# Fused attention and FFN layer on one core: transposes of the maxima beside the second burst of the heads' outputs, and the output projection split one product to three

## What was changed

Two things move, and no arithmetic changes. `transpose_max(w + 1)` goes behind `scores(w, 3)`, directly ahead of `attend_rest(w - 1)`; ScalarE's `empty_mT(w + 1)` goes behind `exps(w, 3)` to match. In `project_o`, each of the two parts has four products (two token blocks `q`, two chunks `c`): the first piece now has one of them and the second piece three, where it was two and two. The first piece waits for the first chunk of `ynT` alone; the wait for the second chunk stands ahead of the products that read it, behind the next score.

```diff
@@ ScalarE, in the stage
                     if last_n and g > 1:
                         h_hi(g - 2, g - 2, 0, MB)
+                    exps(w, 3)
                     if w + 1 < W:
                         empty_mT(w + 1)
-                    exps(w, 3)
                     if w:
                         empty_y(w - 1)
@@ TensorE, project_o
-                    pe.wait_ge(ynT_out, (n + 1) * 2)
-                project(half, v, ynT, w_o, o_full)
+                    pe.wait_ge(ynT_out, n * 2 + 1)
+                for q in range(2):
+                    tb = 2 * v + q
+                    for c in range(KC):
+                        if half is None or half == (0 if (q, c) == (0, 0) else 1):
+                            if c == 1:
+                                pe.wait_ge(ynT_out, (n + 1) * 2)
+                            m = pe.matmul(ps[:, MB, C * q:C * q + C], ynT[:, c, P * tb:P * tb + P], w_o[:, c, :],
+                                          start=c == 0, stop=c == KC - 1)
+                if half != 0:
+                    m.then_inc(o_full, 1)
@@ TensorE, in the stage
                     if more:
                         scores_max(w + 2, 0)
+                    scores(w, 3)
                     if w + 1 < W:
                         transpose_max(w + 1)
-                    scores(w, 3)
                     if w:
                         attend_rest(w - 1)
```

## What the kernel has to compute

```python
q, k, v = (einsum('btc,hcd->bhtd', x, W) + b for W, b in ((Wq, bq), (Wk, bk), (Wv, bv)))
scores = einsum('bhtd,bhsd->bhts', q, k) * D ** -0.5
probs = softmax(scores + causal, axis=-1)              # causal: upper triangle is the lowest float
y = einsum('bhts,bhsd->bhtd', probs, v)                # heads joined: (8, 512, 256)
x = layernorm(x + y @ Wo + bo)
gate = silu((x @ fp8(gate_w)) * gate_scale)
up = (x @ fp8(up_w)) * up_scale
x = layernorm(x + ((gate * up) @ fp8(down_w)) * down_scale)   # 768 inner features
```

## Where the time went without the edit

| | |
|---|---|
| median of the timed runs | 570.0 us |
| the profiled execution, its own time | 571.63 us |
| its span in the trace | 569.9 us |
| granted clock of TensorE, mean | 0.979 |
| TensorE matmuls busy | 536.9 us (94%) |
| VectorE busy | 455.2 us (80%) |
| ScalarE busy | 317.7 us (56%) |
| GpSimd busy | 229.6 us (40%) |
| 153.6 to 200.6 us (four stages): TensorE, VectorE, ScalarE busy | 46.66, 39.95, 30.88 of 47.00 us |

### Its profile

How to read it: one execution, slowest core, us unless ns; L and a number is a source line. 1 busy time by engine, 2 the same in 40 slices (tenths; PEclk the granted TensorE clock), 3 DMA queues, 4 the chain that set the end, 5 groups by cost and what they waited for, 6 DMA issues and landing times.

```text
span 569.9 us, 10675 instructions
## 1 busy us (share of the span) xinstructions
PE 536.9 (94%) x3919; PEld 356.7 (63%) x3921; DVE 455.2 (80%) x808; ACT 317.7 (56%) x579; POOL 229.6 (40%) x251
## 2 busy tenths in 40 slices
PE   8787899999999999999999999997899999999992
PEld 4444365565656656556565665553478888888892
DVE  6887388788888789788888889877647889898875
ACT  3146467676576665766667666663844544445440
POOL 5015143334533534344444353332335544455542
PEclk9899799999999999999999999997999999999997
DMA  4967565746546477545754554600000011110012
GB/s 154 268 168 273 142 185 154 199 165 173 162 150 156 151 209 198 169 119 170 185 161 152 122 187 133 158 15 2 2 0 1 2 38 38 37 39 8 30 38 74
DMA packets 61516, 68.19 MB, mean 120 GB/s; under 512 B 6296, under 2 KB 55832, under 8 KB 61464
## 3 DMA queue, kind: packets, MB, share of 16 engines
q1 hardware_dynamic: 60632, 66.59, 40.4%
q10 hardware_dynamic: 832, 0.92, 0.5%
HBM read 37.62 MB, written 29.61 MB: 118 GB/s over the span
## 4 chain that ended last, share of the span: by engine, by line
PE 83%; DMA 5%; DVE 3%; issue 3%; SPq 2%; ACT 2%; POOL 1%; POOLq 0%; DVEq 0%; ACTq 0%
PE ps L1098 16%; PE ps L961 12%; PE ps L953 12%; PE ps L859 9%; PE ps L867 9%; PE ps L1107 7%; PE ps L934 7%; PE ps L935 4%; PE ps L897 2%; DMA m_scratch<-mrow 2%; PE ps L908 1%; PE ps L979 1%; PE ps L990 1%; DVE nmax L613 1%; DMA q_st<-zero_rows 1%
## 5 line engine op out<-in xcount | busy, mean ns | idle before, releaser
L613 DVE TENSOR_REDUCE nmax<-ps 128x2 f32<-128x1024 f32 (+1 forms) x192 | 197.0, 1041 | 62.4 <-PE ps L935 62.1
L446 ACT ACTIVATE probs<-ps 128x512 f32<-128x512 f32 x320 | 183.9, 596 | 82.7 <-PE ps L953 81.6
L370 POOL TENSOR_SCALAR_AFFINE_SELECT probs<-probs 128x512 f32<-128x512 f32 x128 | 90.7, 722 | 217.8 <-ACT probs L446 217.8
L953 PE MATMUL ps<-q_st,k_st 98*128 98x384 bf16 (+3 forms) x512 | 123.3, 304 | 8.1 <-DMA q_st<-m_scratch 4.5
L397 POOL TENSOR_TENSOR f_l<-f_full,f_h 128x512 fp32r<-128x512 f32 x48 | 63.5, 1324 | 73.6 <-ACT f_h L529 73.6
L934 PE MATMUL ps<-k_st,q_st 98*128 98x256 bf16 (+2 forms) x384 | 82.3, 275 | 5.4 <-DMA k_st<-k_scratch 3.2
L935 PE MATMUL ps<-k_st,q_st 124*128 124x128 bf16 x512 | 84.2, 221 | 0.0
L961 PE MATMUL ps<-probs,v_st 128*32 128x512 f32 (+3 forms) x1024 | 83.5, 444 | 0.2
L953 PEld LDWEIGHTS ps<-q_st,k_st 98*128 98x128 bf16 x512 | 44.3, 98 | 51.5 <-issue 26.0
L524 ACT ACTIVATE sgate<-ps,s_gate 128x512 f32<-128x512 f32 x48 | 32.8, 685 | 60.0 <-PE ps L1098 60.0
L935 PEld LDWEIGHTS ps<-k_st,q_st 124*128 124x128 bf16 x512 | 46.1, 98 | 19.2 <-DVE nmax L613 13.4
(11 more groups left out here) (96 smaller groups left out, 827.7 us busy)
## 6 DMA issues: line engine op xcount, KB each, us to landing
q_st<-q_scratch SPq DMA_DIRECT2D x32, 384.0 KB
k_st<-k_scratch SPq DMA_DIRECT2D x32, 384.0 KB
q_scratch<-part SPq DMA_DIRECT2D x16, 384.0 KB, 3.7
k_scratch<-part SPq DMA_DIRECT2D x16, 384.0 KB, 2.8
xT<-in_attn_xT SPq DMA_DIRECT2D x8, 512.0 KB, 3.8
q_scratch<-part SPq DMA_DIRECT2D x16, 256.0 KB, 3.9
resid<-in_attn_x SPq DMA_DIRECT2D x8, 512.0 KB, 3.8
k_scratch<-part SPq DMA_DIRECT2D x15, 256.0 KB, 2.1
```

The lines of the kernel that those rows point to most:

```text
L370: pool.affine_select(out=blocks, in_=blocks, compare_op=ALU.is_ge, fill=0.0, base=0, pattern=[*pattern, [1, P]], channel_multiplier=-1).th ...
L446: act.activation(probs[:, u, :], ps[:, u % 2, :], ACT.Exp, scale=SCALE).then_inc(exp_done, 1)
L613: dve.tensor_reduce(nmax[:, i, heads[0]:heads[-1] + 1], src, AX.X, ALU.max, negate=True).then_inc(max_taken, 1)
L953: m = pe.matmul(ps[:, u % 2, c0:c0 + T - P * j], k_st[0:RP, g, h, P * j:P * j + P], q_st[0:RP, g, h, P * j:T], start=True, stop=True)
```

## On the chip

The kernel now needs 1.4% less time.

The changed kernel took 562.51 us (median of five runs, 561.78 to 563.61), against 570.0 us before (median of five, 569.36 to 571.98). The ratio on record is 0.9858, with a 95% interval of 0.9841 to 0.9875: 8.1 us less, between 7.1 and 9.1. The two medians differ by 7.5 us, inside that interval.

The account below looks back on a forecast made before the run. The prediction took TensorE's instruction order to set the pace in the attention stages. Its terms summed as 570.0 - 7.8 + 0.5 + 1.0 + 0.6 = 564.3 us, with a range of 562.0 to 567.5 us.

Parts of the forecast that it names:

- gross gain of 7.8: Whole kernel: 5.5 us from the transposes of the maxima in 29 stages plus 2.3 us from the output projection's waits.
- 2.1 us of losses: Taken off the saving: 0.5 us in the opening stages, 1.0 us at sequence boundaries, 0.6 us in the last sequence.
- switch of the weights' width: TensorE, attention stages: each change between 128-column and 32-column weights costs about 0.10 us; two of four go, 0.19 us a stage.
- let every stage keep its saving: Attention stages: 0.19 us saved in each of 29 stages, 5.5 us; the first stages up to 59 us hang on a DMA.
- The 7 us that the prediction saw VectorE have to spare: Four attention stages of 47.00 us: TensorE's matmuls busy 46.66 us, VectorE and ScalarE with 7 us and more to spare.
- The wait of the output projection: Output projection: seven waits for the copy of the second chunk, 2.3 us in all, nearly all covered by other work.
- 0.5 us at the opening: Opening stages: maxima leave ScalarE about 0.6 us later, in a chain ending in a DMA TensorE waits for; 0.5 us lost.
- 1.0 us at the sequence boundaries: Sequence boundaries: the next stack's load is queued behind the later maxima; 1.0 us allowed as loss.
- a last sequence in which the saving might not count: Last sequence: TensorE has gaps there, so 0.6 us of the saving may not count.
- The strongest way to the other side: Most stages: delayed maxima make loads late, about 0.3 us in 30 stages, ending near 572 us; chance of slower 0.06.

## Afterwards

### Why the prediction was right in its direction and mechanism, and too small

The main cause of the gain: in the attention stages TensorE's order is the limit, and the change took 1.12 us out of it in each of seven sequences, 7.8 us, half by each of its two parts. In the traces, the four sequences in the middle took 183.27 us instead of 187.74. With the transposes moved alone the kernel was 3.8 us faster (0.55 us a sequence in the trace), with the uneven pieces alone 3.0 us (0.56 us a sequence in the trace). The measured gain was 8.1 us, from 7.1 to 9.1; the prediction had 5.7, from a gross gain of 7.8 less 2.1 us of losses.

- **The switch of the weights' width was rightly read.** The prediction took 0.10 us for each change between 128-column and 32-column weights, from two distances of score units in one stage, and had two of four vanish. Padding the transposes to 128 columns, in their old place, took the same switches away in another manner: the distance from the last plain score to the heads' outputs fell from 0.63 to 0.43 us and the kernel from 570.6 to 566.75. The Trainium skill, in "TensorEngine Tiling (Array Packing)", "Key Properties", says that a change of the tiling mode drains TensorE. A change of width did cost time in these traces (0.09 to 0.10 us more on either side of the 32-column transposes than with wide ones); none shows the draining itself.
- **Its size was more than predicted, at the spot.** Beside the heads' outputs the transposes save 0.25 us a stage (from 0.63 to 0.38 us) and not 0.19, because not only their switches but their own time goes: the outputs start 0.01 us behind them.
- **And it was less, over a sequence.** The prediction let every stage keep its saving. Four stages save 1.0 us, but with the transposes moved alone a sequence is only 0.55 us shorter. Nearly all that is given back stands in one place of a stage, between the sixth and the seventh score unit, where the second projection's first piece lies: with the transposes moved alone that distance is 1.42 us instead of 1.14 in the stages with `g == 3` (V), 1.22 instead of 1.14 with `g == 1` (output), 1.23 instead of 1.13 in half of those with `g == 0`, and unchanged with `g == 2` (both q and k). The V stages so become 0.04 us longer than before. In these TensorE now comes to the piece before VectorE has emptied the piece's bank. In the changed kernel, too, its weight load waits, and all the V pieces together wait 2.5 us in seven sequences, while before no V piece is listed as waiting for VectorE. The timeline of all engines after, in one such stage (168.46 and 169.88 are the sixth and seventh score unit):

```profile
167.21 0.64 POOL L370 TENSOR_SCALAR_AFFINE_SELECT probs<-probs 128x512 f32<-128x512 f32 x1 [2.20 <-ACT probs L446]
...
167.46 0.79 DVE L586 SCALAR_TENSOR_TENSOR q_d<-qb,qa 128x384 f32<-128x384 fp8e4 x1
...
168.18 0.68 DVE L636 TENSOR_TENSOR v_st<-ps,b_v 128x512 f32<-128x512 f32 x1
...
168.46 0.38 PE L964 MATMUL ps<-q_st,k_st 98*128 98x384 bf16 x2
...
168.91 0.73 PEld L867 LDWEIGHTS ps<-w_v,xT 128*128 128x128 f32 x4 [0.35 <-DVE v_st L636]
168.91 1.13 PE L867 MATMUL ps<-w_v,xT 128*128 128x256 f32 x4
...
169.88 0.38 PE L964 MATMUL ps<-q_st,k_st 98*128 98x384 bf16 x2
```

  And the same stage before:

```profile
171.74 0.55 DVE L586 SCALAR_TENSOR_TENSOR q_d<-qb,qa 128x384 f32<-128x384 fp8e4 x1
171.74 1.03 POOL L370 TENSOR_SCALAR_AFFINE_SELECT probs<-probs 128x512 f32<-128x512 f32 x1 [2.47 <-ACT probs L446]
172.20 0.68 DVE L636 TENSOR_TENSOR v_st<-ps,b_v 128x512 f32<-128x512 f32 x1
...
172.97 0.38 PE L953 MATMUL ps<-q_st,k_st 98*128 98x384 bf16 x2
...
173.19 1.08 PE L867 MATMUL ps<-w_v,xT 128*128 128x256 f32 x4
...
174.11 0.38 PE L953 MATMUL ps<-q_st,k_st 98*128 98x384 bf16 x2
```

  Before, VectorE empties the V bank by 172.88 us and the piece begins at 173.19: 0.3 us of slack. The 7 us that the prediction saw VectorE have to spare in four stages are a sum; at this bank it has no more than that. After, the bank is empty at 168.86 and the load begins at 168.91; without the wait the piece would have come a score unit (0.22 us) behind 168.46, at 168.68. So 0.23 us are given back there at once, and the same in each of the seven V stages. With the fourth score and its exponential ahead, GpSimd's mask now starts 0.25 us before VectorE's operation instead of together with it, and VectorE's takes 0.79 us instead of 0.55, while GpSimd's takes 0.64 instead of 1.03: the one that comes second is held up. With the padded transposes in their old place the mask started 0.20 us ahead, and VectorE's operation took 0.85 us. The Trainium skill, in "SBUF — State Buffer", "SBUF: two separate sides", has VectorE operations with two inputs in SBUF and GpSimd share ports that one holds for a whole instruction. This pair agrees in that only the one that comes second takes longer; it ends 0.48 us behind the end of the first before (GpSimd) and 0.40 us after (VectorE), less than the 0.64 and 0.55 us that they take when first, so it is not held up for the whole of the other's time. That VectorE's longer time comes from the mask was not tried by itself.
- **The wait of the output projection was sized by the wrong number.** The prediction took the idle time that the trace lists for it, 0.34 us seven times, 2.3 us. The trace counts idle time only from the end of the listed 0.38 us of the score unit, which costs the order 0.22; from there to the next product it is 191.94 - 191.44 = 0.50 us, and the pieces themselves run 0.07 us faster in their new order: 0.57 us in that part of the stage, and 0.56 us for a whole sequence with the pieces changed alone, 3.9 us in seven.
- **The step that failed for the sum was the deduction of 2.1 us.** The prediction took off 0.5 us at the opening, 1.0 us at the sequence boundaries, because the maxima leave ScalarE 0.6 us later, and 0.6 us for a last sequence in which the saving might not count. With nothing but that later copy the kernel before took 571.18 us, a ratio of 1.0008 (0.9994 to 1.0022), and its four middle sequences took 187.74 us as before. Why the boundaries don't feel it is seen in the queue, here before (timeline, the DMA queue of SyncE):

```profile
169.72 0.39 SPq L257 DMA_DIRECT2D xT<-in_attn_xT  x1
...
171.04 0.33 SPq L247 DMA_DIRECT2D m_scratch<-mrow  x1
...
173.59 0.62 SPq L251 DMA_DIRECT2D q_st<-m_scratch  x1
```

  and with the copy later:

```profile
169.92 0.40 SPq L257 DMA_DIRECT2D xT<-in_attn_xT  x1
...
172.04 0.33 SPq L247 DMA_DIRECT2D m_scratch<-mrow  x1
173.74 0.62 SPq L251 DMA_DIRECT2D q_st<-m_scratch  x1
```

  The store of the maxima is issued 1.00 us later, 0.80 us later beside the big load of `xT` ahead of it, and the load that waits for the store goes out 0.15 us later, 0.05 us earlier beside that of `xT`. The store used to take 2.55 us to be followed and now takes 1.70. By the landing times in the traces the store landed 0.19 us behind `xT` in the one (173.57 and 173.38) and 0.18 us in the other (173.72 and 173.54), whenever it was issued. So the delay was taken out of time that the store spent behind other transfers. At the last boundary no `xT` load stands ahead. There the wait grew from 0.39 to 1.14 us with the later copy alone, but the last sequence up to the FFN took only 0.07 us more in that trace (47.22 us instead of 47.15), because a later stage of it ran at a granted clock of 0.87 instead of 0.75; and in the changed kernel the wait is not there at all. At the opening no loss is shown: that stretch took 22.53 us in the changed kernel and 22.35 before, but 22.79 with the pieces alone, where the copy had not moved. The last sequence, from its first score unit to the first product of the FFN, went from 414.43 - 367.28 = 47.15 us to 404.57 - 358.55 = 46.02, 1.13 us less like the others. It came otherwise there: its first stage is 0.49 us shorter (the wait of 0.39 us is gone too), its second 0.74, its third, in which TensorE waits 3.42 us for VectorE, 0.10 longer. So part of the transposes' saving did not count in it, as predicted, and the wait that went made up for it.

So the gross 7.8 us was what came, but by luck, because two errors met: the transposes brought 3.9 us instead of 5.5, the pieces 3.9 us instead of 2.3. Taking off the 2.1 us was what went wrong.

The strongest way to the other side, that late maxima make TensorE wait in most stages for some 572 us, did not come: none of the middle sequences shows a wait on a DMA among TensorE's waits.

What stays open: the cause of the smaller part of what is given back, some 0.2 us a sequence. The stages with output pieces show 0.08 us of it; there the weight load of the second piece starts 0.05 us behind the end of VectorE's emptying of the bank. None of this was tried by itself, and whether the later copy costs time at the last boundary in most runs is not shown either.

### What to carry to other kernels

Where TensorE is dense, look at the distances between starts, not at the idle times: a narrow transpose alone among wide matmuls cost 0.20 us more than the same one padded to their width (0.63 and 0.43 us for the same stretch), and directly ahead of others of its width it cost 0.01 us. A wait in the middle of a stage is worth the whole gap between starts (0.50 us here, of which 0.34 was called idle), and other work in the order can cover it if the first piece needs only what came early. A delay of a chain through DMA should be deducted only where the trace shows that the chain's own start, and not the queue in front of it, sets its end; and a saving per stage should be checked against the slack of the engine that empties the next bank.

### What the runs showed of the hardware

Transposes with 32-column weights and the 32-column products behind them started 0.01 us apart; transposes padded to 128 columns and the wide score unit behind them started 0.06 us apart. A 32-column transpose between wide matmuls took 0.15 us from the one ahead of it and 0.16 us to the one behind. VectorE's operation with two inputs in SBUF took 0.55 us where it began no later than GpSimd's mask, and 0.79 us where the mask had begun 0.25 us earlier; the mask took 1.03 and 0.64 us.
